# Router of the first six token tiles: float32 transposes on TensorE replaced by split float16 operands and the DMA crossbar

## The chip, the cores and the metric

The kernel runs on one core of a Trainium2 chip. The metric is the device time of one execution in microseconds (us). The core has TensorE (PE; its weight loads are shown as PEld), VectorE (DVE), ScalarE (ACT), GpSimd (POOL) and SyncE (SP), which here only issues DMAs. All of them run their own instruction streams and meet at semaphores.

## The reference

The input x is 4 sequences of 256 tokens with 256 features, in float32. `ln` is a layer norm without weights.

```python
a = attention(ln(x))                  # 16 heads of 128, causal, summed over the heads
x = x + ln(a)                         # the "mid" stream
h = ln(x)
logits = h @ router_weight.T + router_bias         # 64 experts
scores = softmax(logits); w, idx = top_k(scores, 8)
y = h * w.sum() + sum_k w[k] * expert_bias[idx[k]]
out = x + ln(y)
```

The experts are bias rows only, so the expert part of a token is a 64-long row of chosen weights times the 64x256 matrix of expert biases.

## The kernel before

The 1024 tokens are 8 tiles of 128. Attention is 64 units (`UNITS`): unit U is head U % 16 of sequence U // 16. Every float32 operand of attention is split in two float16 parts (`_hi`, and `_lo` = the rest), and a product is three matmuls (hi·hi, hi·lo, lo·hi; `SPLIT`, or `SPLIT_CHUNKS` with two halves of the 256 features).

The order of each engine is written out by hand. In pass U of the loop, PE issues `scores(U+1)` (L863, L866), `project_qk(U+2)` (L890), `add_head(U-2)` (L944), half of a `project_v` (L908), then the steps that `FINISH_FROM` puts there, then `values(U-1)` (L926, L930). Below, "pass U" is the stretch from the first L863 matmul of `scores(U+1)` to the next such matmul. DVE in the same pass: `invert_sums(U)` (L732), `sums_low(U-2)` (L724), `negate_scores(U+1)` (L696, L698), in odd passes `values_low` (L686), then the finishing steps, then `queries_keys_low(U+2)` (L717), then the few steps of `STEPS_AT_END`. The next pass of PE cannot begin before that L717, since `scores(U+2)` reads its `qk_lo`. POOL normalises the softmax of one unit in a pass (L395, L397), makes its high part (L404) and its low part (L406, 128x384), and then does its finishing steps. For units 15 to 61 (`CROSSBAR`), SP waits for L406 and issues one DMA transpose of `probs` into `pT` (L287, six blocks of 128x128 float16), which PE reads in `values(U)` at the end of pass U+1.

A token tile e is finished (norm, router, mix, norm) once its sequence's attention is summed. `FINISH_FROM` gives for tiles 0 to 5 the pass F from which the steps are laid into the loops, at distances from F that each engine's `STEPS` holds; tiles 6 and 7 are finished after the last unit. Per tile, in the order of the data:

- DVE norm of the attention (distance 2, 3), POOL residual (3), DVE statistics of mid (4) and `norm mid` h_sb (5, L279).
- PE `turn mid` (4): two float32 transposes of x_mid (L836); ACT copies them out of PSUM (5, L458).
- PE `route` (5): float32 matmuls with the centred router weights (L843); DVE `logits` (6, L614) multiplies by the deviation and adds the bias; `top` and `strike` at the end of pass 6 (L623, L626).
- DVE `choose` (7, L631: 64 columns, from `struck` and `expo`, both in SBUF) and `sum top` (L636); PE `turn chosen` (7, L848); ACT copy (8, L467); PE `mix` (8, L851: float32, 64 rows by 256 columns); DVE `mix` (9, L641), `mix stats` and `mix moments` (10).
- POOL `mix rstd` (11), `norm mix` (12, L363 and L366), `output` (13, L370), then SP stores the tile (14).

The prediction's other names: `inverse_deviation` is POOL's pair L272 and L274; `keep_busy` are PE transposes of the identity in the tail.

Of the kernel before, what the change touches and what calls it, by code (L numbers as in the profile page):

```python
# [49 lines left out]
FINISH_FROM = {0: 16, 1: 24, 2: 32, 3: 40, 4: 48, 5: 54}  # L50
# [33 lines left out]
def layer_kernel(nc, x, weights, router_w, router_b, expert_b, out):  # L84
# [3 lines left out]
    with ExitStack() as ctx:  # L88
# [36 lines left out]
        rw_mid = sb("rw_mid", [P, KD, EXPERTS], F32)  # L125
        averager = sb("averager", [P, P], F32)
        rb_sb = sb("rb_sb", [P, EXPERTS], F32)
        eb_sb = sb("eb_sb", [EXPERTS, D], F32)
# [20 lines left out]
        chosenT = [sb(f"chosenT{i}", [P, P], F32) for i in lanes]  # L149
        y_sb = [sb(f"y_sb{i}", [P, D], F32) for i in lanes]  # L150
# [29 lines left out]
        pT_landed = [sem(f"pT_landed{s}") for s in range(2)]  # L180
        out_stored = sem("out_stored")
# [26 lines left out]
        midT_ready = sem("midT_ready")  # L208
        expo_ready = sem("expo_ready")
# [15 lines left out]
        h_ready = sem("h_ready")  # L225
        logit_biased = sem("logit_biased")
# [55 lines left out]
        def _(sp):  # L282
# [6 lines left out]

            def store(e):  # L290
                sp.wait_ge(out_ready, e + 1)
                sp.dma_start(out_dram[:, e, :], out_sb[:, e, :]).then_inc(out_stored, 16)
# [3 lines left out]
            for h in range(HEADS):  # L296
# [10 lines left out]
                if b == B:  # L307
                    sp.dma_start(rw_sb[:, :, :], router_w).then_inc(small_loaded, 16)
                    sp.dma_start(rb_sb[:, :], router_b).then_inc(small_loaded, 16)
                    sp.dma_start(eb_sb[:, :], expert_b).then_inc(small_loaded, 16)  # L310
            stores = {first + 14: e for e, first in FINISH_FROM.items()}
            for U in CROSSBAR:
                turn_on_crossbar(U)
                if U in stores:
                    store(stores[U])
            for e in range(TILES):
                if FINISH_FROM.get(e, UNITS) + 14 not in CROSSBAR:
                    store(e)
# [3 lines left out]
        def _(pool):  # L322
# [20 lines left out]
            def finish(e, step):  # L343
# [7 lines left out]
                if step == "mid rstd":  # L351
                    inverse_deviation(pool, "mid", lane, EPS, 1.0, e + 1)
                if step == "mix eps":
                    pool.wait_ge(consts_ready, 2)
                    pool.wait_ge(expo_ready, e + 1)
                    nc.gpsimd.tensor_scalar(mix_eps[lane][:, :], expo_sum[lane][:, :], expo_sum[lane][:, 0:1], EPS,
# [11 lines left out]
                if step == "output":  # L368
# [3 lines left out]

            STEPS = {2: ("attn rstd",), 3: ("residual",), 4: ("mid rstd",), 7: ("mix eps",), 11: ("mix rstd",),
                     12: ("norm mix",), 13: ("output",)}
# [61 lines left out]
        def _(act):  # L436
# [17 lines left out]
            def finish(e, step):  # L454
                lane = lane_of(e)
                if step == "copy mid":
                    act.wait_ge(mid_turned, e + 1)
# [7 lines left out]
                if step == "copy chosen":  # L465
                    act.wait_ge(chosen_turned, e + 1)
# [68 lines left out]
            for U in range(1, LATER):  # L535
# [8 lines left out]
                vo_high(U + 5)  # L544
            for U in range(LATER, UNITS):
# [19 lines left out]
        def _(dve):  # L565
# [25 lines left out]
            def finish(e, step):  # L591
# [73 lines left out]
                if step == "output":  # L665
# [7 lines left out]
                     5: ("norm mid",), 6: ("logits", "negate max"), 7: ("choose", "sum top"), 9: ("mix",),  # L673
                     10: ("mix stats", "mix moments")}
            STEPS_AT_END = {6: ("top", "strike")}

            def centre_router():
                dve.wait_ge(small_loaded, 16 * 3)
                dve.wait_ge(router_averaged, 1)
                for c in range(KD):  # L680
                    nc.vector.tensor_tensor(rw_mid[:, c, :], rw_sb[:, c, :], aux_ps[0][:, D:D + EXPERTS],
                                            ALU.subtract).then_inc(router_centred, 1)

# [97 lines left out]
            for U in range(LATER, UNITS):  # L781
# [7 lines left out]
                elif U % 2 and U > LATER + 1:  # L789
                    values_low(U // 2)  # L790
                for e, step in finish_steps(STEPS, U):
# [6 lines left out]
            finish(5, "mix stats")  # L798
            finish(5, "mix moments")
# [242 lines left out]
```

## Time and profile before

| | us |
|---|---|
| median of three runs | 281.64 (281.02 to 282.39) |
| the profiled execution, its own time | 284.02 |
| its span, first to last instruction | 282.2 |
| PE busy in the span | 265.4 (94%) |
| DVE / POOL / ACT busy | 205.6 / 194.6 / 164.5 |
| mean granted clock of TensorE | 0.985 |

The views used are: the page's busy times and 40 slices; busy time by stretch, where each stretch is one pass; the timelines of PE, DVE, POOL and SP inside single passes; the instructions of one line; and the waits. In a timeline row the first number is the start, the second the duration, both in us, then come engine, line, operation, what is written and read, the shapes, and in brackets the idle time before it with what ended it.

### The profile page before, as it was taken

To read this page: it belongs to the slowest core of one execution; us is meant where nothing else is said; L and a number is where in the kernel's file an instruction comes from. 1 tells how busy PE (TensorE), PEld (TensorE's weight loads), DVE (VectorE), ACT (ScalarE), POOL (GpSimd) and SP (SyncE) were. 2 spreads that over 40 slices of the span, in tenths; PEclk is the share of its full clock that TensorE was granted. 3 is DMA by queue.
4 is the path that set the end of the run, shared out by engine and by line. 5 is a ranking of instruction groups with operands and counts; after the bars stand their busy time and mean duration, and the time that the engine had idled before them with its cause. 6 is when DMAs were issued, how large, how long until landed. Compare 5 with 4: busy or idle time off the path is not lost.

```text
span 282.2 us, 7172 instructions
## 1 busy us (share of the span) xinstructions
PE 265.4 (94%) x2503; PEld 233.0 (83%) x2503; DVE 205.6 (73%) x687; ACT 164.5 (58%) x497; POOL 194.6 (69%) x365
## 2 busy tenths in 40 slices
PE   7987999999999999999999999999999999998762
PEld 7666988898989899899989898989889998996650
DVE  3889999998755667587757666767667766767674
ACT  3776877785756556556546665555656555666130
POOL 4199999964256865589766976698558977775262
PEclk9999999999999999999999999999999999999985
DMA  7996400000021222212322222222321232222001
GB/s 219 396 383 215 143 11 2 0 2 0 3 53 33 58 57 58 56 32 59 74 58 56 59 50 65 49 58 58 76 51 36 59 74 58 58 54 49 2 20 37
DMA packets 42563, 20.35 MB, mean 72 GB/s; under 512 B 38240, under 2 KB 40480, under 8 KB 42528
## 3 DMA queue, kind: packets, MB, share of 16 engines
q1 hardware_dynamic: 42528, 19.90, 27.4%
q8 instruction: 20, 0.33, 0.5%
q14 instruction: 15, 0.12, 0.2%
HBM read 9.60 MB, written 1.05 MB: 38 GB/s over the span
## 4 chain that ended last, share of the span: by engine, by line
PE 60%; POOL 17%; DVE 8%; DMA 5%; issue 4%; ACT 3%; SPq 0%; POOLq 0%; DVEq 0%; ACTq 0%
PE qk_ps L890 19%; PE v_ps L908 10%; PE o_ps L944 9%; PE z_ps L926 6%; PE s_ps L866 5%; DMA pT<-probs 3%; POOL expos L397 3%; PE z_ps L930 3%; PE s_ps L863 3%; POOL expos L395 2%; POOL w_lo L387 2%; DMA w_raw<-in_weights_dram 2%; POOL probs L406 2%; POOL w_hi L381 2%; PE pT_ps L944 2%
## 5 line engine op out<-in xcount | busy, mean ns | idle before, releaser
L495 ACT ACTIVATE qk_hi<-qk_ps 128x512 f16<-128x512 f32 x63 | 37.3, 593 | 50.7 <-PE qk_ps L890 50.7
L890 PE MATMUL qk_ps<-xT_hi,w_hi 128*128 128x256 f16 x252 | 61.9, 273 | 0.2
L890 PE MATMUL qk_ps<-xT_lo,w_hi 128*128 128x256 f16 x252 | 61.8, 273 | 0.0
L395 POOL TENSOR_SCALAR expos<-expos,inv_sum 128x128 f32<-128x128 f32 x63 | 24.1, 383 | 47.2 <-DVE inv_sum L732 46.2
L717 DVE SCALAR_TENSOR_TENSOR qk_lo<-qk_ps,qk_hi 128x512 f16<-128x512 f32 x63 | 43.5, 690 | 15.1 <-ACT qk_hi L495 13.7
L724 DVE SCALAR_TENSOR_TENSOR z_lo<-z_ps,z_hi 128x256 f16<-128x256 f32 x64 | 27.1, 424 | 35.5 <-ACT z_hi L508 35.4
L890 PE MATMUL qk_ps<-xT_hi,w_lo 128*128 128x256 f16 x252 | 48.1, 273 | 0.0
L406 POOL TENSOR_TENSOR probs<-expos,probs 128x384 f16<-128x384 f32 x47 | 43.0, 915 | 4.0
L508 ACT ACTIVATE z_hi<-z_ps 128x256 f16<-128x256 f32 x64 | 24.5, 384 | 30.0 <-PE z_ps L930 29.7
L944 PE MATMUL o_ps<-w_hi,z_hi 128*128 128x256 f16 x112 | 30.6, 273 | 2.6 <-DVE z_lo L724 2.6
L908 PE MATMUL v_ps<-w_hi,xT_hi 128*128 128x256 f16 x128 | 31.4, 273 | 0.4 <-DVE w_lo L568 0.4
L488 ACT ACTIVATE expos<-neg_scores,neg_max 128x256 f32<-128x256 f32 x64 | 31.7, 495 | 0.0
L397 POOL TENSOR_SCALAR expos<-expos,inv_sum 128x256 f32<-128x256 f32 x63 | 31.6, 502 | 0.0
L908 PE MATMUL v_ps<-w_lo,xT_hi 128*128 128x256 f16 x128 | 31.4, 273 | 0.0
L944 PE MATMUL o_ps<-w_lo,z_hi 128*128 128x256 f16 x112 | 30.5, 273 | 0.0
L944 PE MATMUL o_ps<-w_hi,z_lo 128*128 128x256 f16 x112 | 30.5, 273 | 0.0
L486 ACT ACTIVATE expos<-neg_scores,neg_max 128x128 f32<-128x128 f32 x64 | 25.2, 394 | 4.2 <-DVE neg_max L698 4.0
L890 PEld LDWEIGHTS qk_ps<-xT_hi,w_hi 128*128 128x128 f16 x252 | 24.7, 98 | 3.3 <-issue 0.3
L890 PEld LDWEIGHTS qk_ps<-xT_hi,w_lo 128*128 128x128 f16 x252 | 24.7, 98 | 2.8
L890 PEld LDWEIGHTS qk_ps<-xT_lo,w_hi 128*128 128x128 f16 x252 | 24.7, 98 | 2.8
L698 DVE CUSTOM_DVE_ANT_0 neg_scores<-s_ps,mask 128x256 f32<-128x256 f32 x64 | 26.9, 420 | 0.0
L404 POOL CAST probs<-expos 128x384 f16<-128x384 f32 x47 | 23.7, 504 | 3.0
(166 smaller groups left out, 725.7 us busy)
## 6 DMA issues: line engine op xcount, KB each, us to landing
w_raw<-in_weights_dram SPq DMA_DIRECT2D x16, 512.0 KB, 7.1
out_dram<-out_sb SPq DMA_DIRECT2D x8, 128.0 KB, 2.0
x_sb<-in_x_dram SPq DMA_DIRECT2D x3, 256.0 KB, 8.4
pT<-probs SPq DMA_TRANSPOSE x47, 2.8
x_sb<-in_x_dram SPq DMA_DIRECT2D x2, 128.0 KB, 2.1
rw_sb<-in_router_w_dram SPq DMA_DIRECT2D x1, 64.0 KB, 8.5
eb_sb<-in_expert_b_dram SPq DMA_DIRECT2D x1, 64.0 KB, 9.2
rb_sb<-in_router_b_dram SPq DMA_DIRECT2D x1, 32.0 KB, 8.3
```

The lines of the kernel that those rows point to most:

```text
L395: nc.gpsimd.tensor_scalar(expos[:, s, 0:P], expos[:, s, 0:P], inv_sum[:, s, 0:1], P_SCALE, ALU.mult, ALU.mult)
L397: nc.gpsimd.tensor_scalar(expos[:, s, P:PCOLS], expos[:, s, P:PCOLS], inv_sum[:, s, 1:2], P_SCALE, ALU.mult, ALU.mult).then_inc(probs_scal ...
L406: nc.gpsimd.tensor_tensor(probs[:, s, PCOLS:2 * PCOLS], expos[:, s, :], probs[:, s, 0:PCOLS], ALU.subtract).then_inc(probs_split, 1)
L486: nc.scalar.activation(expos[:, s, 0:P], neg_scores[:, s, 0:P], ACT.Exp, bias=neg_max[:, s, 0:1], scale=-1.0, accum_out=row_sum[:, s, 0:1])
L488: nc.scalar.activation(expos[:, s, P:PCOLS], neg_scores[:, s, P:PCOLS], ACT.Exp, bias=neg_max[:, s, 1:2], scale=-1.0, accum_out=row_sum[:, ...
L495: nc.scalar.activation(qk_hi[:, U % 2, :], qk_bank(U)[:, :], ACT.Copy, scale=QKV_DOWN).then_inc(qk_hi_done, 1)
L698: nc.vector.tensor_tensor_reduce(neg_scores[:, s, P:PCOLS], s_ps[:, P:PCOLS], mask[:, :], -S_SCALE, HUGE, ALU.add, ALU.min, neg_max[:, s, ...
L717: nc.vector.scalar_tensor_tensor(out=qk_lo[:, U % 2, :], in0=qk_bank(U)[:, :], scalar=QKV_DOWN, in1=qk_hi[:, U % 2, :], op0=ALU.mult, op1= ...
L724: nc.vector.scalar_tensor_tensor(out=z_lo[:, U % 2, :], in0=z_ps[:, 0:SEQ], scalar=Z_DOWN, in1=z_hi[:, U % 2, :], op0=ALU.mult, op1=ALU.su ...
L890: last = nc.tensor.matmul(qk_bank(U)[:, part * SEQ:(part + 1) * SEQ], w[i][:, h, base + c * P:base + (c + 1) * P], xT[j][:, c, b * SEQ:(b ...
L908: last = nc.tensor.matmul(v_ps[G % 2][:, a * 2 * DH:(a + 1) * 2 * DH], xT[i][:, c, first:first + P], w[j][:, h:h + 2, VW + c * P:VW + (c + ...
L944: last = nc.tensor.matmul(o_bank(b, a), z[i][:, s, a * P:(a + 1) * P], w[j][:, h, OW:OW + D], start=first, stop=(h == HEADS - 1 and n == 2 ...
```

## The change

For tiles 0 to 5 the router and the mix get their operands in another way:

- `h_sb` is computed at 8 times its value (`X_SCALE`; POOL's `mid rstd` and `mix eps` carry the factor). ACT writes its float16 high part (`h high`, distance 6), DVE the rest (`h low`, 6), side by side in `h_parts` (128x512 float16). SP transposes them by one DMA (`turn_mid`, 6, ahead of that pass's transpose of `probs`). The two PE transposes and the ACT copy of 128x256 are gone.
- `route` (7, was 5) is six float16 matmuls with 64 moving columns, with the router weights split once in high and low parts. `logits` is now at 8, `choose` at 9.
- The chosen weights are split likewise (`chosen high` ACT, `chosen low` DVE, 10) and turned by one DMA of 128x128 (`turn_chosen`, 10). The PE transpose and ACT's copy of it are gone. `mix` (11, was 8) is two float16 matmuls of 256 columns.
- The later steps move by two or three passes: DVE `mix` 12, `mix stats` 13; POOL `mix rstd` 13, `norm mix` 14, `output` 15; store 16. Tile 5 starts at pass 50 instead of 54, and its `mix stats`, `mix moments`, `mix rstd` and `norm mix` move from behind the loops into them.
- One more load (the expert biases again, for partitions 64 to 127) and a one-off split of router weights and biases (ACT before pass 16, DVE in pass 17).

Tiles 6 and 7 keep the float32 path. Cut to its core:

```diff
-FINISH_FROM = {0: 16, 1: 24, 2: 32, 3: 40, 4: 48, 5: 54}
+FINISH_FROM = {0: 16, 1: 24, 2: 32, 3: 40, 4: 48, 5: 50}
+TURN_MID, TURN_CHOSEN, STORE = 6, 10, 16
@@ SyncE
+            def turn_mid(e):
+                sp.wait_ge(h_split, e + 1)
+                if e >= len(lanes):
+                    sp.wait_ge(logits_ready, e - len(lanes) + 1)
+                sp.dma_start_transpose(hT[lane][:, :, :, :].rearrange("p i c r -> p (i c) r"),
+                                       h_parts[lane][:, :]).then_inc(hT_landed[lane], 16)
+            def turn_chosen(e):
+                sp.wait_ge(chosen_split, e + 1)
...
+                sp.dma_start_transpose(partsT[lane][:, :].rearrange("p (c r) -> p c r", r=P),
+                                       chosen_parts[lane][:, :]).then_inc(partsT_landed[lane], 16)
+                    sp.dma_start(eb_sb[EXPERTS:2 * EXPERTS, :], expert_b).then_inc(small_loaded, 16)
+            for U in range(CROSSBAR[0], UNITS):
+                for e, first in FINISH_FROM.items():
+                    if U == first + TURN_MID: turn_mid(e)
+                    if U == first + TURN_CHOSEN: turn_chosen(e)
+                    if U == first + STORE: store(e)
+                if on_crossbar(U):
+                    turn_on_crossbar(U)
@@ GpSimd
-            STEPS = {..., 7: ("mix eps",), 11: ("mix rstd",), 12: ("norm mix",), 13: ("output",)}
+            STEPS = {..., 9: ("mix eps",), 13: ("mix rstd",), 14: ("norm mix",), 15: ("output",)}
-            finish(5, "mix rstd")
             finish(6, "attn rstd")
             finish(7, "attn rstd")
-            finish(5, "norm mix")
             finish(6, "mid rstd")
@@ ScalarE
+                if step == "h high":
+                    nc.scalar.activation(h_parts[lane][:, 0:D], h_sb[lane][:, :], ACT.Copy)
+                if step == "chosen high":
+                    nc.scalar.activation(chosen_parts[lane][:, 0:EXPERTS], chosen[lane][:, 0:EXPERTS], ACT.Copy)
-            STEPS = {5: ("copy mid",), 8: ("copy chosen",)}
-            STEPS_AT_END = {6: ("exponentials",)}
+            STEPS = {6: ("h high",), 10: ("chosen high",)}
+            STEPS_AT_END = {8: ("exponentials",)}
@@ VectorE
+                if step == "h low":
+                    nc.vector.tensor_tensor(h_parts[lane][:, D:2 * D], h_sb[lane][:, :],
+                                            h_parts[lane][:, 0:D], ALU.subtract).then_inc(h_split, 1)
+                if step == "chosen low":
+                    nc.vector.tensor_tensor(chosen_parts[lane][:, EXPERTS:2 * EXPERTS], chosen[lane][:, 0:EXPERTS],
+                                            chosen_parts[lane][:, 0:EXPERTS], ALU.subtract)
-                     5: ("norm mid",), 6: ("logits", "negate max"), 7: ("choose", "sum top"), 9: ("mix",),
-                     10: ("mix stats", "mix moments")}
-            STEPS_AT_END = {6: ("top", "strike")}
+                     5: ("norm mid",), 6: ("h low",), 8: ("logits", "negate max"), 9: ("choose", "sum top"),
+                     10: ("chosen low",), 12: ("mix",), 13: ("mix stats", "mix moments")}
+            STEPS_AT_END = {8: ("top", "strike")}
@@ TensorE
+                if step == "route":
+                    pe.wait_ge(hT_landed[lane], 16 * (e // len(lanes) + 1))
+                    for n, (i, j, c) in enumerate(SPLIT_CHUNKS):
+                        last = nc.tensor.matmul(aux[:, D:D + EXPERTS], hT[lane][:, i, c, :], rw[j][:, c, :],
+                                                start=(n == 0), stop=(n == 5))
+                if step == "mix":
+                    pe.wait_ge(partsT_landed[lane], 16 * (e // len(lanes) + 1))
+                    nc.tensor.matmul(aux[:, 0:D], partsT[lane][:, :], eb_hi[:, :], start=True, stop=False)
+                    nc.tensor.matmul(aux[:, 0:D], partsT[lane][0:EXPERTS, :], eb_lo[0:EXPERTS, :],
+                                     start=False, stop=True).then_inc(mix_ready, 1)
-            STEPS = {4: ("turn mid",), 5: ("route",), 7: ("turn chosen",), 8: ("mix",)}
+            STEPS = {7: ("route",), 11: ("mix",)}
```

## Rows read from the trace of the kernel before

**Rows 1.** The page: busy time of each engine, its share of the span, instructions.
```profile
PE 265.4 (94%) x2503; PEld 233.0 (83%) x2503; DVE 205.6 (73%) x687; ACT 164.5 (58%) x497; POOL 194.6 (69%) x365
```
**Rows 2.** Busy time by stretch, passes 20, 21, 23, 24, 25; the third last column is PEclk.
```profile
96.36:100.19 3.83, 3.83 (x41) 3.49 (x39) 2.35 (x9) 2.34 (x7) 2.86 (x7) 1.00 0.33 66
100.19:104.19 4.00, 4.00 (x43) 3.68 (x41) 2.76 (x9) 2.13 (x7) 2.42 (x5) 1.00 0.27 51
107.80:111.54 3.74, 3.74 (x41) 3.38 (x38) 3.33 (x12) 2.05 (x8) 2.52 (x5) 1.00 0.21 41
111.54:115.89 4.35, 4.35 (x42) 3.48 (x39) 1.84 (x8) 2.51 (x8) 2.82 (x6) 1.00 0.38 76
115.89:119.50 3.61, 3.61 (x40) 3.27 (x37) 2.76 (x9) 1.85 (x6) 1.68 (x3) 1.00 0.26 50
```
**Rows 3.** Timeline of PE at a pass's start: starts of neighbouring float16 matmuls.
```profile
130.55 0.22 PE L863 MATMUL s_ps<-qk_hi 128*128 128x128 f16 x1
130.60 0.22 PE L863 MATMUL s_ps<-qk_lo,qk_hi 128*128 128x128 f16 x1
...
130.72 0.27 PE L866 MATMUL s_ps<-qk_hi 128*128 128x256 f16 x1
130.82 0.27 PE L866 MATMUL s_ps<-qk_lo,qk_hi 128*128 128x256 f16 x1
```
**Rows 4.** Weight loads by line: float16 and float32; count, busy us, mean ns.
```profile
L863 PEld LDWEIGHTS s_ps<-qk_lo,qk_hi 128*128 128x128 f16 x64 | 6.3, 98 | 0.0
L843 PEld LDWEIGHTS aux_ps<-rw_mid,midT 128*128 128x128 f32 x24 | 3.2, 192 | 0.1
```
**Rows 5.** Timelines of DVE and POOL in pass 31, which starts at 138.24.
```profile
140.35 0.71 DVE L631 SCALAR_TENSOR_TENSOR chosen<-struck,expo 128x64 f32<-128x64 f32 x1
141.24 0.68 DVE L717 SCALAR_TENSOR_TENSOR qk_lo<-qk_ps,qk_hi 128x512 f16<-128x512 f32 x1
...
140.07 0.91 POOL L406 TENSOR_TENSOR probs<-expos,probs 128x384 f16<-128x384 f32 x1
```
**Rows 6.** Instructions by line, L631: duration in ns as min/median/max.
```profile
L631 DVE SCALAR_TENSOR_TENSOR chosen<-struck,expo x8: 226/706/712, 109.9 to 274.0; 128x64 f32<-128x64 f32 x8
```
**Rows 7.** Timeline of DVE in pass 57, 238.30 to 241.91: two finishing steps, then L717.
```profile
240.42 0.47 DVE L641 SCALAR_TENSOR_TENSOR y_sb<-h_sb,top_sum,aux_ps 128x256 f32<-128x256 f32 x1
240.81 0.41 DVE L279 TENSOR_SCALAR attn_n<-attn,mv_attn,rstd_attn 128x256 f32<-128x256 f32 x1
241.13 0.68 DVE L717 SCALAR_TENSOR_TENSOR qk_lo<-qk_ps,qk_hi 128x512 f16<-128x512 f32 x1
```
**Rows 8.** Timelines of DVE and POOL in pass 26, which starts at 119.50.
```profile
121.13 0.42 DVE L259 BATCH_NORM_STATS2 bn_mix<-y_sb 128x6 f32<-128x256 f32 x1
...
121.14 0.92 POOL L406 TENSOR_TENSOR probs<-expos,probs 128x384 f16<-128x384 f32 x1
```
**Rows 9.** The page's DMA issues (median us to landing), and the waits: us, times, longest.
```profile
pT<-probs SPq DMA_TRANSPOSE x47, 2.8
...
PEld z_ps L926 <- DMA pT<-probs: 1.9, 4, 0.6
```
**Rows 10.** Two neighbouring transposes: SP's issue ns, us to landing; PE's wait.
```profile
L287 SPq DMA_TRANSPOSE pT<-probs x2: 1211/1212/1212, 194.9 to 198.2; - x2
...
DMA to landing us min/median/max: 2.8/3.6/4.5
...
199.38 0.39 PE L926 MATMUL z_ps<-pT,v_hi 128*128 128x256 f16 x2 [0.31 <-DMA pT<-probs]
```
**Rows 11.** Timeline of the tail: tile 5's last norm on POOL, tiles 6 and 7 behind it.
```profile
269.82 0.18 DVE L264 BATCH_NORM_AGGREGATE mv_mid<-bn_mid 128x2 f32<-128x6 f32 x1
270.07 0.56 POOL L366 TENSOR_SCALAR y_n<-y_sb,rstd_mix,mix_shift 128x256 f32<-128x256 f32 x1
270.71 0.19 POOL L272 TENSOR_SCALAR var_mid<-mv_mid 128x1 f32<-128x1 f32 x1
...
272.49 0.28 DVE L614 SCALAR_TENSOR_TENSOR logit<-v_ps,rstd_mid,rb_sb 128x64 f32<-128x64 f32 x1 [0.38 <-POOL rstd_mid L274]
```

More of the change, by code:

```diff
@@ L180, in layer_kernel @@
         pT_landed = [sem(f"pT_landed{s}") for s in range(2)]
+        hT_landed = [sem(f"hT_landed{i}") for i in lanes]
+        partsT_landed = [sem(f"partsT_landed{i}") for i in lanes]
         out_stored = sem("out_stored")
@@ L225, in layer_kernel @@
         h_ready = sem("h_ready")
+        experts_split = sem("experts_split")
+        h_split = sem("h_split")
+        chosen_split = sem("chosen_split")
         logit_biased = sem("logit_biased")
@@ L351, in finish @@
                 if step == "mid rstd":
-                    inverse_deviation(pool, "mid", lane, EPS, 1.0, e + 1)
+                    inverse_deviation(pool, "mid", lane, EPS, X_SCALE ** -2 if e < INSIDE else 1.0, e + 1)
                 if step == "mix eps":
@@ L371, in finish @@
                                             ALU.add).then_inc(out_ready, 1)
-            STEPS = {2: ("attn rstd",), 3: ("residual",), 4: ("mid rstd",), 7: ("mix eps",), 11: ("mix rstd",),
-                     12: ("norm mix",), 13: ("output",)}
+            STEPS = {2: ("attn rstd",), 3: ("residual",), 4: ("mid rstd",), 9: ("mix eps",), 13: ("mix rstd",),
+                     14: ("norm mix",), 15: ("output",)}
             def weights(h):
@@ L609, in finish @@
                     normalised(dve, "mid", lane, h_sb[lane][:, :], x_mid[lane][:, :], e + 1, h_ready)
-                if step == "logits":
+                if step == "h low":
+                    dve.wait_ge(h_high, e + 1)
+                    nc.vector.tensor_tensor(h_parts[lane][:, D:2 * D], h_sb[lane][:, :], h_parts[lane][:, 0:D],
+                                            ALU.subtract).then_inc(h_split, 1)
+                if step == "chosen low":
+                    dve.wait_ge(chosen_high, e + 1)
+                    nc.vector.tensor_tensor(chosen_parts[lane][:, EXPERTS:2 * EXPERTS], chosen[lane][:, 0:EXPERTS],
+                                            chosen_parts[lane][:, 0:EXPERTS], ALU.subtract).then_inc(chosen_split, 1)
+                if step == "logits":
+                    dve.wait_ge(logits_ready, e + 1)
+                    nc.vector.scalar_tensor_tensor(out=logit[lane][:, :], in0=aux_of(e)[:, D:D + EXPERTS],
+                                                   scalar=1.0 / (X_SCALE * W_SCALE), in1=rb_sb[:, :], op0=ALU.mult,
+                                                   op1=ALU.add).then_inc(logit_biased, 1)
+                if step == "logits of mid":
                     _, _, _, rstd = norm_of[f"mid{lane}"]
@@ L797, in _ @@
             sums_low(UNITS - 2)
-            finish(5, "mix stats")
-            finish(5, "mix moments")
             sums_low(UNITS - 1)
@@ L803, in _ @@
                             (7, "residual"), (6, "mid moments"), (7, "mid stats"), (7, "mid moments"),
-                            (6, "logits"), (6, "negate max"), (7, "logits"), (6, "top"), (7, "negate max"),
+                            (6, "logits of mid"), (6, "negate max"), (7, "logits of mid"), (6, "top"), (7, "negate max"),
                             (7, "top"), (6, "strike"), (6, "choose"), (7, "strike"), (7, "choose"),
@@ L848, in finish, with mixed_by, routed_by @@
                     nc.tensor.transpose(aux[:, 320:320 + P], chosen[lane][:, :], ident[:, :]).then_inc(chosen_turned, 1)
-                if step == "mix":
-                    pe.wait_ge(chosenT_ready, e + 1)
-                    nc.tensor.matmul(aux[:, 0:D], chosenT[lane][0:EXPERTS, :], eb_sb[:, :],
+                if step == "mix chosen":
+                    pe.wait_ge(chosenT_ready, e - INSIDE + 1)
+                    nc.tensor.matmul(aux[:, 0:D], chosenT[lane][0:EXPERTS, :], eb_sb[0:EXPERTS, :],
                                      start=True, stop=True).then_inc(mix_ready, 1)
-            STEPS = {4: ("turn mid",), 5: ("route",), 7: ("turn chosen",), 8: ("mix",)}
+            STEPS = {7: ("route",), 11: ("mix",)}
+            def mixed_by(U):
+                return sum(1 for first in FINISH_FROM.values() if first + 11 < U)
+            def routed_by(U):
+                return sum(1 for first in FINISH_FROM.values() if first + 7 <= U)
             def scores(U):
@@ L1004, in _ @@
                 keep_busy(4)
-            for step in ("route", "turn chosen", "mix"):
+            for step in ("route mid", "turn chosen", "mix chosen"):
                 for e in (6, 7):
```

77 lines of the change are left out of this document (61 added, 16 removed).

## The prediction

> **What bounds the kernel now.** I read the page's busy times first: PE is busy 94% of the span, DVE 73%, POOL 69% [rows 1]. Shares do not say what a cut is worth, so next I cut the span at the first matmul of each `scores` and asked for the busy times of single passes. A pass without finishing work on PE takes 3.61 us with PE busy for all of it at a granted clock of 1.00 [rows 2]. That is what its matmuls need: neighbouring float16 matmuls start 0.11 us apart at 256 columns and 0.055 apart at 128 [rows 3], and 30 of the first with 6 of the second make 3.63. So PE's instruction stream sets the pace, and each finishing step on PE lengthens its pass: `turn mid` to 3.83 (+0.22), `route` to 4.00 (+0.39), `turn chosen` to 3.74 (+0.12), `mix` to 4.35 (+0.74) [rows 2]. What has to be watched is how near the others are. DVE's L717 ends a pass's work for PE. In pass 57 it ended 3.51 after the pass's start and the pass still took 3.61 [rows 7]; in pass 31 it ended at 3.68 and the next pass began at 3.73 [rows 5]. So PE is held as soon as L717 ends later than about 3.56.
>
> **PE's own work.** Removed: 0.22 + 0.39 + 0.12 for six tiles, 4.4 us. `mix` is removed six times too, but tile 5's lies in pass 62, behind the last `project_qk`, where PE waits for the softmax of unit 63; I count five, 3.7 us. Together 8.1. Added: `mix` is two float16 matmuls of 256 columns, 2 x 0.11 = 0.22. `route` is six matmuls with 64 columns, a size not in the trace. From below: half of the 128-column spacing, 6 x 0.027 = 0.16. From above: the duration of a float16 weight load, 6 x 0.098 = 0.59 [rows 4]. I take 6 x 0.055 = 0.33, the row it is nearest to: with a load per matmul the spacing goes down to 0.055 [rows 3], and the four float32 loads and matmuls of the old `route`, also 64 columns, came 0.39 / 4 = 0.098 apart while their loads take 0.192 [rows 2, 4], about twice the float16 load, as the spacing is about twice 0.055. That says that loads pace such matmuls. Added: 6 x 0.55 = 3.3. Net on PE: -4.8 us.
>
> The Trainium skill, "TensorE: Matmul & The Clock Gate", section Back-to-back issue gap, gives about 81 ns for sustained pairs of load and matmul at 128 columns; the trace has 55 ns for that pair [rows 3], so the measurement decides. By the page `route` would cost at least 0.49 and the net would be 1 us smaller.
>
> **What held nothing before and is late now.** The long passes hid DVE work, and the new places give DVE its work in passes that PE leaves at 3.61. Step by step, by the DVE rows (an instruction starts some 0.08 before the end of the one before it; `v_lo` ends at 2.2 in odd passes [rows 5]):
> - Distance 9, `choose`. L631 alone takes 0.23, mostly 0.71 [rows 6]: in pass 31 it ends 0.08 after POOL's L406 [rows 5]. L717 then ends at 3.68. The pass was 3.73 because of `turn chosen`; without that it is still 3.73. Cost 0.12 for tiles 0 to 3; tiles 4 and 5 have the other tile's `route` or `mix` in the pass. 0.5 us.
> - Distance 13, which is the next tile's distance 5: `mix stats` 0.42, moments 0.18, `norm mid` 0.41 behind `v_lo` [rows 7, 8, 11] end at about 3.1, L717 at 3.68. 0.12 in passes 29, 37, 45.
> - Passes 52 and 53, where tiles 3, 4 and 5 meet. 52: `mix` 0.47, and statistics and moments of two tiles, 1.2, from 1.5 on: L717 ends at 3.67, 0.1. 53: statistics, moments and two norms behind `v_lo`: L717 ends at 4.0, 0.45.
> - Distance 6, `h low`, and 10, `chosen low`: both have two SBUF inputs, as L631. In an even pass DVE is free at 1.6 after the start and L406 starts at 1.64 [rows 8]. If DVE is first, `h low` takes 0.47 (L641's columns [rows 7]), `chosen low` 0.23, L717 is on time, and L406 is late by up to 0.3. If L406 is first, they end at 2.6 to 2.9; only where `chosen low` has the next tile's statistics behind it (passes 26, 34, 42, 50) does L717 slip, to 3.8: 0.25 each. I take DVE first, by the order of the starts.
>
> Sum +1.4, bounds 0 and 3. The one-off splits (ACT 0.6 us before pass 16, DVE in pass 17) lie beside a DVE slot of 1 us and count as nothing to 0.1. The extra load of 64 KB is one of SP's issues ahead of weights that are used many passes later: nothing. The Trainium skill, "SBUF — State Buffer", section Who interferes with whom, says that a DVE instruction with two SBUF inputs contends with one of GpSimd that reads SBUF, and that issue order decides who blocks. L631 agrees. By that rule alone the twelve new subtractions may go either way: between 0 and 1.0 us of the sum.
>
> **The crossbar.** SP waits for `h_split` ahead of the transpose of `probs`. Normally L406 ends 2.6 after the pass's start [rows 8], the transpose lands 2.8 later [rows 9], at 5.4, and PE reads it at the end of the next pass, 2 x 3.61 - 0.49 = 6.73 (0.49 are the six matmuls of `values`): slack 1.35. `h low` is done at 2.0 and SP's issue takes 1.21 for six blocks [rows 10], for four between 0.8 and 1.21: SP is free at 2.9 to 3.2, where L406 is now late anyway. If `h low` is blocked, SP is free at 3.8 to 4.1, the landing at 6.9, and PE reads at 7.06 because `route` lies in between. `chosen low` with one block is done earlier. So 0, up to 0.3 us per tile from above. Overlapping transposes do not slow each other: the one issued at 198.18 landed after 2.8 us although its neighbour, issued at 194.86, was in flight until 199.3 [rows 10].
>
> That neighbour is the second matter. Nine of the 47 landings take 4.2 to 4.6 us instead of 2.8; the slack is 1.35, so PE is held 0.35 or more where nothing else stretches the passes. Five of them held PE, 1.4 us in all, four long enough to be listed [rows 9, 10]. The others fell where `route` or `mix` gave slack. With 2.5 us less of such stretching and with later issues at distance 6 I expect about 2.2: +0.8, bounds -1.4 and +2.5.
>
> **The tail.** Tile 5's `norm mix` now runs inside POOL's loop. Before, mid's moments of tile 6 are there at 270.00, but POOL is in L366 until 270.63 and L272 starts at 270.71; the logits of tile 7 come at 272.49 behind the second of these pairs [rows 11]. All after that is a chain. -0.65, bounds 0 and -1.3 (the clock falls in the last slices, and an earlier chain may escape or meet it).
>
> **Sum.** -8.1 + 3.3 + 1.4 + 0.8 - 0.65 = -3.25 us. On the profiled execution, 284.0 us with a span of 282.2, that is 280.8 and 279.0. Its own time is 2.4 above the median, of which 1.8 lies outside its span; I take the difference over to the median: 281.64 - 3.25 = 278.4.
>
> **Rivals.**
> 1. Transposes hold PE; the other side. If a transpose queued behind another starts only when that one has landed, `probs` at distance 6 is issued at 2.0 + 2.8 = 4.8 and lands at 7.6 against 7.06, 0.5 per tile, and at distance 10 at 1.8 + 2.8, landing at 7.4 against 6.95, 0.45 per tile: 5.7 us in all, and 278.4 + 5.7 = 284.1. It decides from 0.27 us of wait per new transpose (3.25 / 12). For it: nothing in the trace has a transpose queued directly behind another. Against it: the overlapping pair [rows 10]. Chance 0.08.
> 2. DVE becomes the bound. All subtractions lose to L406, the passes with three tiles cost double, and late landings fall on bare passes: +1.2 + 1.7 over the sum, so 281.3, no change. For it: L631 was blocked in most tiles [rows 6]. Chance 0.15.
> 3. It does not do what it says: `route` is paced by the full load, 0.59, and float16 `mix` saves less. Then 1.6 to 2 us of the 4.8 go: 280.2, faster by about 0.5%. Chance 0.07.
> 4. More than I forecast: DVE's added work finds gaps (0.4 instead of 1.4), late landings stay at 1.4 or vanish, and the tail keeps its clock: 276.3 and below. Chance 0.15.
> 5. The forecast, 276.7 to 280.2: chance 0.55.
>
> **How the numbers follow.** Predicted 278.4. The range must leave out no more than 2 in 10: rival 1 (0.08) lies above it, rival 2 within, and a third of rival 4 (0.05), where every bound falls together, below; 275.9 to 281.4. A measurement of this kernel can tell about 0.5% from no change, 1.4 us, so faster means below 280.2. Faster: 0.55 + 0.15 + half of rivals 3 = 0.74, with a few hundredths from rival 2: 0.76. Same: the rest of 2 and 3 and a part of 1, 0.16. Slower 0.08.
>
> **What would show each step.** Busy time by pass: passes at distance 4 and 5 at 3.61 (or 3.73 at 5), distance 7 at 3.94, distance 11 at 3.83, distance 9 at 3.73. `route` matmuls 0.055 apart. L717's end beyond 3.56 in passes 29, 37, 45, 53, and nowhere else but distance 9. `h low` about 0.47 against 1.0 if blocked; L406 longer than 0.92 where DVE went first. The transposes' time to landing, still 2.8 with three neighbours in flight, and PE's waits for DMA near 2.2 us. Tile 6's L272 right behind its moments in the tail. I am wrong if PE waits for `pT` or `hT` in most tiles, or if many passes at 3.61 turn into 3.8.

## The result and the profile after

The changed kernel takes 280.5 us in the median (278.7 to 281.2, 19 runs) beside 282.1 (281.0 to 282.9, 19 runs) of the kernel before on the same chip: ratio 0.9937, 95% interval 0.9923 to 0.9952, so 1.8 us less (1.3 to 2.2). Measured again in another session it was 0.995 (0.992 to 0.998). I had forecast 3.25 us less. The direction holds and the time lies inside the range; about 1.4 us of the gain did not come.

The page's busy times and the same cut by passes as in [rows 2] (columns: stretch, its length, then busy time and count of PE, PEld, DVE, ACT, POOL, then PEclk, DMA share, GB/s); passes 20, 23, 25, 27, 31 and 53:

```profile
PE 260.4 (94%) x2497; PEld 229.2 (82%) x2497; DVE 209.9 (76%) x701; ACT 164.6 (59%) x499; POOL 194.5 (70%) x365
...
95.08:98.69 3.61, 3.61 (x39) 3.27 (x37) 2.35 (x10) 2.34 (x7) 2.98 (x6) 1.00 0.29 57
105.91:110.16 4.25, 3.96 (x45) 3.50 (x43) 2.50 (x9) 1.85 (x6) 2.72 (x6) 1.00 0.78 81
113.77:117.50 3.73, 3.73 (x40) 3.27 (x37) 3.33 (x12) 2.05 (x8) 2.50 (x5) 1.00 0.14 26
121.26:125.31 4.05, 4.05 (x40) 3.39 (x39) 3.22 (x10) 1.85 (x6) 3.58 (x7) 1.00 0.28 57
136.24:140.02 3.78, 3.78 (x45) 3.44 (x43) 2.49 (x9) 1.85 (x6) 2.94 (x6) 1.00 0.29 56
218.69:223.06 4.37, 3.79 (x38) 3.27 (x37) 3.82 (x14) 2.40 (x8) 3.95 (x9) 1.00 0.16 32
```

PE is 5 us less busy than in [rows 1]. Passes at distance 4 and 5 are back at 3.61. A pass with `route` now takes 3.78 (31), one with `mix` 4.05 (27), one with `choose` 3.73 (25), as before. In two of these rows PE's busy time is shorter than the pass, so something else held it: pass 23 (a landing) and pass 53 (DVE).

What `route` and `mix` cost is in PE's timeline; the third row is PEld, the bracket is idle time and what ended it:

```profile
139.35 0.19 PE L922 MATMUL aux_ps<-rw_hi,hT 128*128 128x64 f16 x1
139.38 0.19 PE L922 MATMUL aux_ps<-rw_lo,hT 128*128 128x64 f16 x1
...
124.59 0.09 PEld L932 LDWEIGHTS aux_ps<-eb_lo,partsT 64*128 64x128 f16 x1 [0.21 <-issue]
...
124.39 0.27 PE L931 MATMUL aux_ps<-eb_hi,partsT 128*128 128x256 f16 x1
124.59 0.28 PE L932 MATMUL aux_ps<-eb_lo,partsT 64*128 64x256 f16 x1
124.80 0.39 PE L1028 MATMUL z_ps<-pT,v_hi 128*128 128x256 f16 x2
```

Matmuls with 64 columns start 0.03 apart, so `route` costs 0.17, near my bound from below. The second matmul of `mix` starts 0.20 behind the first, and the next one 0.21 behind it, not 0.11: the load of the 64-row weights starts 0.20 behind the matmul ahead of it, and the next load 0.21 behind that. A load of 128 rows behind one of 128 rows comes 0.11 ahead of its own matmul. `mix` costs 0.43.

Pass 53 in DVE's timeline, with POOL's row beside it:

```profile
221.26 0.82 DVE L301 TENSOR_SCALAR h_sb<-x_mid,mv_mid,rstd_mid 128x256 f32<-128x256 f32 x1
222.01 0.40 DVE L301 TENSOR_SCALAR attn_n<-attn,mv_attn,rstd_attn 128x256 f32<-128x256 f32 x1
222.33 0.67 DVE L794 SCALAR_TENSOR_TENSOR qk_lo<-qk_ps,qk_hi 128x512 f16<-128x512 f32 x1
...
221.02 0.91 POOL L452 TENSOR_TENSOR probs<-expos,probs 128x384 f16<-128x384 f32 x1
```

The first norm takes 0.82 instead of 0.40, ending 0.15 after POOL's L452; `qk_lo` ends 4.31 us into the pass.

Now the landings. The waits of PE in the changed kernel (total us, times, longest), then SP's transposes around pass 22, and PE's row at the end of pass 23:

```profile
PEld aux_ps L932 <- issue: 1.3, 6, 0.2
PEld z_ps L1028 <- DMA pT<-probs: 1.2, 3, 0.5
PE z_ps L1028 <- DMA pT<-probs: 0.7, 2, 0.4
...
104.26 1.19 SPq L318 DMA_TRANSPOSE hT<-h_parts  x1
105.54 4.17 SPq L309 DMA_TRANSPOSE pT<-probs  x2
...
109.66 0.39 PE L1028 MATMUL z_ps<-pT,v_hi 128*128 128x256 f16 x2 [0.29 <-DMA pT<-probs]
```

Pass 22 starts at 102.30. SP is busy with `hT` until 105.45, so `probs` goes out at 3.24 in the pass, not 2.6. That transpose landed after 4.1 us instead of 2.8. The DMA rows of 106.8 to 108.2 show what else ran in that time (packets, MB, and their time as a share of 16 engines in that stretch):

```profile
q1 hardware_dynamic: 496, 0.13, 157.9%
q8 instruction: 1, 0.02, 5.1%
```

Queue q8 brings instructions in blocks of 16 KB: 20 in the span. That they are PE's is inferred from the count (PE has 2497 matmuls and as many loads, 250 to a block) and from shift_12 and shift_24 below, which move them. The two traces of this kernel that I have show the landings of units 22, 35, 38, 42 and 58 at 4.1 to 4.4 us (and 18 in the second), and in each a q8 block starts 1.3 to 2.4 us behind SP's issue. The Trainium skill, "Runtime: NRT & Kernel Launch", section Instruction fetch mechanics, says that instructions come in blocks of 16 KB, 256 instructions, and that crossing a block is mostly hidden. The size agrees. That it is hidden is true for PE's own stream: passes 16, 36 and 46 have a block in them and take 3.61 or 3.62. The transpose beside it pays 1.3 to 1.6 us.

A block near a transpose is needed for a late landing but doesn't make one by itself. In the 18 traces of this study all 117 landings of `probs` after more than 3.8 us have a block that starts 0.8 to 2.7 us behind the issue; but of the 128 blocks that start 2.1 to 2.4 behind it, only 68 made the landing late. Unit 18 shows the race: with a block 2.31 behind the issue it landed after 2.8 us, and in the second trace, with one 2.24 behind, after 4.35. The packets show what is late. A block is one packet that takes 0.9 to 1.7 us (5.1% of 16 engines over 1.4 us, above, is 1.1 us on one engine). A transpose of `probs` ends with 32 packets of 4 bytes. For unit 35, issued at 153.55, 30 of them have run by 155.84; the block runs from 155.93 to 156.87, and the last two start with its end. The rows are the stretches 155.60:156.00, 155.95:156.84 and 156.84:156.95:

```profile
DMA packets 118, 0.04 MB, mean 98 GB/s; under 512 B 117, under 2 KB 117, under 8 KB 117
DMA packets 0, 0.00 MB, mean 0 GB/s; under 512 B 0, under 2 KB 0, under 8 KB 0
DMA packets 2, 0.00 MB, mean 0 GB/s; under 512 B 2, under 2 KB 2, under 8 KB 2
```

The tail, POOL's and DVE's rows that answer to [rows 11]:

```profile
266.02 0.18 DVE L286 BATCH_NORM_AGGREGATE mv_mid<-bn_mid 128x2 f32<-128x6 f32 x1
...
266.36 0.19 POOL L294 TENSOR_SCALAR var_mid<-mv_mid 128x1 f32<-128x1 f32 x1 [0.85 <-DVE mv_mid L286]
266.63 0.55 POOL L296 TENSOR_TENSOR rstd_mid<-var_mid,minus_half 128x1 f32<-128x1 f32 x1
```

POOL is free and waits for tile 6's moments, as forecast.

### The profile page after: what moved, and what is told of

It reads as the page before. It is cut to its first block, busy times and chain, and to the rows that moved or that the text cites. A ratio compares the mean times of both kernels' runs of the same rounds, so it can differ in the third digit from the quotient of the medians.

```text
span 277.8 us, 7200 instructions
## 1 busy us (share of the span) xinstructions
PE 260.4 (94%) x2497; PEld 229.2 (82%) x2497; DVE 209.9 (76%) x701; ACT 164.6 (59%) x499; POOL 194.5 (70%) x365
## 4 chain that ended last, share of the span: by engine, by line
PE 65%; POOL 11%; DVE 10%; DMA 6%; ACT 3%; issue 3%; SPq 2%; POOLq 0%; DVEq 0%; ACTq 0%
PE qk_ps L992 21%; PE v_ps L1010 11%; PE o_ps L1046 10%; PE z_ps L1028 6%; PE s_ps L968 5%; DMA pT<-probs 5%; PE s_ps L965 3%; PE z_ps L1032 3%; POOL expos L443 2%; POOL w_lo L433 2%; POOL w_hi L427 2%; POOL w_raw L425 2%; DMA w_raw<-in_weights_dram 1%; PE pT_ps L1046 1%; POOL expos L441 1%
## 5 line engine op out<-in xcount | busy, mean ns | idle before, releaser
L441 POOL TENSOR_SCALAR expos<-expos,inv_sum 128x128 f32<-128x128 f32 x63 | 23.4, 371 | 42.7 <-DVE inv_sum L809 41.2
L452 POOL TENSOR_TENSOR probs<-expos,probs 128x384 f16<-128x384 f32 x47 | 43.7, 930 | 4.0
```

The source lines that it names most:

```text
L441: nc.gpsimd.tensor_scalar(expos[:, s, 0:P], expos[:, s, 0:P], inv_sum[:, s, 0:1], P_SCALE, ALU.mult, ALU.mult)
L452: nc.gpsimd.tensor_tensor(probs[:, s, PCOLS:2 * PCOLS], expos[:, s, :], probs[:, s, 0:PCOLS], ALU.subtract).then_inc(probs_split, 1)
```

## The experiments

For traces I use one measure throughout: the loop, from the first matmul of `scores(17)` to that of `scores(63)`. It leaves out the start, which varies by 1 us between executions, and the tail. Each expectation explains its own letters for its theories.

**The kernel before, again.** A control: how far one trace may be from another.

> The kernel before, unchanged, for a second trace and for the spread between executions. The profiled execution on which the prediction rested had a span of 282.2, while the median of the timed ones implies one near 280.3 (282.1 less the 1.8 outside the span). Theory A (late landings): the pass loop is the variable part; this trace has under 0.7 us of PE time held by late transposes of probs (1.4 in the first trace) and passes 16 to 62 take 174.5 to 175. Theory B (head): passes 16 to 62 take 175.5 as before and the first scores matmul starts near 10.6 instead of 11.3 us. Ratio 1.000 by both, within 0.002.

Measured 0.9993 (0.997 to 1.001). Its trace has a loop of 175.27 us, the one before had 175.52; the spans are 280.8 and 282.2. The profiled execution on which I predicted was a long one. Of the 1.4 us between the spans 0.25 lie in the loop, 0.5 ahead of it and 0.7 in the tail. Theory A had expected a loop of 174.5 to 175 and missed; theory B had the earlier start (10.76 instead of 11.29) and the loop's length.

**The mix matmul with 128 rows (full_rows).**

```
-nc.tensor.matmul(aux[:, 0:D], partsT[lane][0:EXPERTS, :], eb_lo[0:EXPERTS, :], ...)
+nc.tensor.matmul(aux[:, 0:D], partsT[lane][:, :], eb_lo[:, :], ...)
```

> The changed kernel with the second matmul of mix at 128 rows (all of partsT against all of eb_lo, which holds the biases in both halves) instead of 64. In the changed kernel that load of 64 rows starts only after the matmul before it (0.21 us of idle), and mix stretches its pass by 0.43 instead of 0.22. If the missing overlap comes from the 64 rows: passes 27, 35, 43, 51, 59 and 61 shorten by 0.21 each, 1.3 us, ratio to the kernel before 0.989. Rival (the switch from one accumulation to the next costs it, whatever the rows): nothing, 0.9937.

```profile
124.86 0.27 PE L931 MATMUL aux_ps<-eb_hi,partsT 128*128 128x256 f16 x1
124.97 0.27 PE L932 MATMUL aux_ps<-eb_lo,partsT 128*128 128x256 f16 x1
125.08 0.38 PE L1028 MATMUL z_ps<-pT,v_hi 128*128 128x256 f16 x2
...
PEld z_ps L1028 <- DMA pT<-probs: 4.1, 7, 1.0
```

Ratio 0.9915 (0.989 to 0.995); in a later session 0.9934 (0.991 to 0.996). The matmuls of this kernel's rows are 0.11 apart and its mix passes take 3.83: the 64 rows did cost 0.21 six times, 1.26 us. The median gained only some 0.5 us (error 0.7). In the traces the waits for `pT` grew from 1.2 to 4.1 us, more than what the passes gave. An edit that touches neither SP nor the crossbar changed what landings cost.

**Tiles in pairs.** Tiles 1 and 3 moved next to 0 and 2, so that steps of two tiles share passes.

```
-FINISH_FROM = {0: 16, 1: 24, 2: 32, 3: 40, 4: 48, 5: 50}
+FINISH_FROM = {0: 16, 1: 18, 2: 32, 3: 34, 4: 48, 5: 50}
```

> The changed kernel with FINISH_FROM 16, 18, 32, 34, 48, 50, so that both tiles of a sequence run two passes apart and choose and mix stats fall into passes that route or mix stretches anyway. Theory (DVE holds PE by the late end of the qk_lo subtraction, 0.11 in four choose passes, 0.09 in three mix stats passes, 0.09 and 0.76 in passes 52 and 53): these 1.6 us go except for 0.1 to 0.4 where route hides only 0.17: about -1.3, ratio 0.989. Rival (the gain is eaten by the transposes that then lie closer together, or POOL gets late): between 0 and -0.4, ratio 0.992 to 0.994.

Measured 0.9991 (0.997 to 1.001): all of the gain gone, the expectation missed. The holds moved instead of vanishing (pass 21: `h_sb` 1.00 and `attn_n` behind it, 4.09), and ten waits of PEld for `pT` make 5.0 us.

**Without the twelve new transposes (no_turns).** Left out: both new transposes of each tile; `hT` and `partsT` hold zeros, all else stays.

> Leaves out the twelve DMA transposes of h_parts and chosen_parts (PE multiplies zeros instead of them; it waits for the subtractions). Everything else as in the changed kernel. Theory A (the new transposes delay those of probs, which then land late more often or with less slack): 1.0 us or more faster than the changed kernel, ratio 0.990 or less, and the issue of the probs transposes in passes at distance 6 and 10 back at 2.6 to 2.7 us after the start of the pass. Rival (the transposes cost nothing; what is missing in the change lies in PE, DVE or the head): within 0.3 us of the changed kernel, ratio 0.993 to 0.995.

Measured 0.9899 (0.987 to 0.993), about 1.1 us under the changed kernel with an error of 0.8. By the medians the transposes cost something, either by standing ahead of `probs` on SP or by being there. The trace doesn't show it: `probs` goes out at 2.5 to 2.7 again at distance 6 and 10 up to pass 50, yet the loop is 172.71 us beside 172.63 and 173.09 of the changed kernel, and units 22, 35, 38 and 42 land late without any new transpose. The next runs were to tell these apart.

**New transposes behind probs.** First the changed kernel again, then with SP's order turned round (behind), then that with 128 rows (behind_full), and then without VectorE's two subtractions per tile (behind_no_low; left out: the low halves of h and of the chosen weights, which are zero).

```
-    (turn_mid(e), turn_chosen(e) of this U)
     if on_crossbar(U):
         turn_on_crossbar(U)
+    (turn_mid(e), turn_chosen(e) of this U)
```

> The changed kernel once more, as the neighbour of the other three. Its deterministic terms are known from its trace; what varies is how long TensorE is held in values (L1028) by a probs transpose that landed late: 1.18 us in the trace at hand. Theory A (the new transposes stand ahead of the probs transpose on SP and push its issue from 2.6 to 3.2 us in the pass, so that slack falls by 0.6 us and an instruction fetch catches it): late units again among those whose pass has a new transpose (22, 26, 34, 38, 42, 54, 56, 58), held 1 to 4 us; ratio 0.993 to 0.995. Theory B (fetches hit wherever they fall, the order on SP doesn't matter): late units spread over all passes.

> Both new transposes of a tile are issued by SP behind the probs transpose of the same pass, not ahead of it. The probs transpose then goes out at 2.6 us in the pass again, and hT is issued near 3.8 and lands near 6.2, that is 2.6 us into the next pass, before the route at 3.1. Theory A: the late landings at units 22, 38, 42 and 58 go or hold TensorE 0.6 us less each; 0.7 to 1.2 us under the changed kernel, ratio 0.989 to 0.991. Theory B: the same time as the changed kernel, 0.9935 to 0.995. If route then waits for hT, passes 23, 31, 39, 47, 55, 57 get longer and it loses 1 us or more: 0.997.

> The order of the run before, and the second mix matmul with 128 rows instead of 64. The mix passes go from 4.04 to 3.83 us (six of them, one in the last passes), so 1.0 to 1.2 us less than the run before it, whatever theory holds there: ratio 0.985 to 0.987 under theory A, 0.990 under theory B.

> The run before, and VectorE's two subtractions per tile (h low 0.42 us, chosen low 0.39 us) left out; the low halves of h and of the chosen weights are zero instead, transposes and matmuls stay. This prices VectorE's share alone. By the passes of the changed kernel it takes away the lengthening of passes 29, 37, 45 and 52 (0.09 each), 26 (0.15) and part of 53 (0.76): 0.7 to 1.2 us, ratio 0.982 to 0.984. If VectorE's extra work costs nothing on the path, the ratio is that of the run before.

Measured 0.995 (0.992 to 0.998), 1.0006 (0.999 to 1.002), 0.9954 (0.994 to 0.997), 0.9947 (0.993 to 0.997). The order alone loses 1.6 us (error 0.9) where I expected a gain of 1: theory A of these texts, as a remedy, fell. The reason stands in PE's timeline of behind, pass 23:

```profile
110.69 0.19 PE L923 MATMUL aux_ps<-rw_hi,hT 128*128 128x64 f16 x1 [0.67 <-DMA hT<-h_parts]
```

`hT` now goes out at 4.0 us of pass 22 and would land 2.8 into pass 23, where `route` wants it at 2.94. With an instruction block beside it (unit 22, and tile 2's in pass 39) it needs 3.4 us instead of 2.4, and PE waits at `route`; tiles 2 and 4's `mix` likewise (3.5 instead of 2.3). The wait was not taken away, it changed hands. The 128 rows are worth 1.5 us here (error 0.7), beside 1.3 by the passes. VectorE's subtractions are worth 0.2 us, within the error of 0.7: my 0.7 to 1.2 was a miss. Passes 29, 37, 45, 52 and 53 keep their length without them (3.71, 3.71, 3.70, 3.70, 4.39); only pass 26 falls, from 3.77 to 3.62.

**No landing can hold PE (the still pair).** `values` reads a constant tile for units 15 to 61 and waits for nothing; all transposes run as before. Left out: the attention weights of those units.

```
-pe.wait_ge(pT_landed[s], 16 * slot_count(U))
+src = pT_still[:, :] if on_crossbar(U) else pT[:, s, :]
```

> The kernel before, but TensorE's values (L926, L930) read a constant tile (64.0) for units 15 to 61 and wait for no probs transpose; all 47 transposes still run into pT, so the queue, SP and the fetches stay as they are. A late landing can't hold TensorE here. Left out: the attention weights of those units. What it gains on the kernel before is what late landings cost that kernel in an execution of middle length. Theory C (late landings cost both kernels, the changed one more, since its SP issues later in twelve passes): 1.0 to 1.5 us less than before, ratio 0.995 to 0.9965. Rival D (the missing gain is on VectorE or TensorE themselves): the same, 0.995 to 0.9965, since before's own trace has 1.1 to 1.3 us of it.

> The same edit on the changed kernel; the new transposes and their waits stay. Theory C: the pair differs by what I had predicted without late landings, 3.5 to 4 us (ratio of this to before_still 0.986 to 0.9875), so ratio to before 0.982 to 0.984: 2.5 to 3.5 us under the changed kernel. Rival D: the pair differs by 1.5 to 2 us, as the two kernels do, ratio to before 0.989 to 0.9905.

> full_rows once more beside these two, for a narrower interval: 0.9915 again within 0.002. Under theory C it keeps 2.5 to 3.5 us of held time on top of what the still pair shows; under rival D no more than 1.5 us.

| | ratio to before | 95% | loop in the trace, us |
|---|---|---|---|
| before_still | 0.9973 | 0.996 to 0.999 | 174.12 |
| after_still | 0.9860 | 0.984 to 0.988 | 171.50 |

This splits the result. With landings out of the way the change is worth 0.9860 / 0.9973 = 0.989, 3.2 us (2.4 to 3.9). Landings cost the kernel before 0.8 us (0.3 to 1.2) and the changed one (0.9937 - 0.9860) x 282, 2.2 us (1.4 to 2.9). So 1.4 us, with an error of about 0.9, of what the engines gained went to landings: theory C by the medians. The expectations' ranges were both missed, as 0.9860 lies between C's 0.982 to 0.984 and D's 0.989 to 0.9905; the pair's 3.2 us is nearer C. The traces don't show the 1.4: their loops are 1.4 and 1.2 us longer than the still one before, and 1.1 and 1.6 after. The transposes themselves are as late as ever in after_still, only nobody waits:

```profile
DMA to landing us min/median/max: 2.7/2.8/4.5
```

**SP free before probs is ready (early_low).** On full_rows; both splits half a pass earlier:

```
 ACT  -STEPS = {6: ("h high",), 10: ("chosen high",)}
      +STEPS_AT_END = {5: ("h high",), 8: ("exponentials",), 9: ("chosen high",)}
 DVE  +STEPS_FIRST = {6: ("h low",), 10: ("chosen low",)}   (behind invert_sums)
```

> On full_rows: ScalarE's and VectorE's two splits per tile move half a pass ahead (high halves behind the exponentials of the pass before, low halves first in the pass, as scalar_tensor_tensor), so SP issues a tile's new transpose near 0.8 us of the pass instead of 1.9 and is free again at 2.0, before the probs transpose at 2.6. Theory E (the changed kernel loses its 1.5 us extra in late landings because the new transposes, standing just ahead on SP, push twelve probs transposes 0.65 us later; behind them they hit route and mix instead): probs slack 1.35 in all passes, held time back near the 0.8 us of the kernel before; 0.7 to 1.5 us under full_rows, ratio 0.987 to 0.990. Rival F (more transposes in the queue alone make the fetches and so the landings late, wherever they are issued): the ratio of full_rows, 0.992 to 0.993.

> The run before, with values reading the constant tile for units 15 to 61 and waiting for no probs transpose (left out: the attention weights of those units). The gap between it and early_low is what late landings still cost there: 0.5 to 1.0 us under theory E, 2 us or more under rival F. Itself 1.0 us under after_still, for the 128 rows: ratio 0.982 to 0.984.

> early_low with tile 3 begun at unit 38 instead of 40, so that its mix stats no longer meet norm mid of tile 4 and norm attn of tile 5 in pass 53 (4.38 us in the changed kernel). Pass 53 near 3.85, pass 45 at 3.61, pass 51 up by 0.1: 0.3 to 0.6 us under early_low, ratio 0.985 to 0.988; no gain if the pass is held by something else than VectorE.

Measured 0.9876 (0.985 to 0.991), 0.9807 (0.978 to 0.984) and 0.9879 (0.986 to 0.990). early_low is the fastest whole kernel of this study, 278.8 us beside 282.4: 3.5 us under the kernel before and about 1.8 under the changed one. Its loop is 171.76 us, that of its still form 170.08, so landings hold PE for 1.7 us, and by the medians 1.9 (error 1.2); full_rows had 173.94 and 174.03, against about 170.2 that its passes sum to without holds, 3.7. Half of the held time went, not all: theory E is right in direction and wrong in size, as `probs` still goes out at 2.84 in pass 22. Why, in SP's, POOL's and DVE's rows of early_low (the pass starts at 103.25):

```profile
103.91 1.19 SPq L318 DMA_TRANSPOSE hT<-h_parts  x1
106.09 4.57 SPq L309 DMA_TRANSPOSE pT<-probs  x2
...
103.41 0.62 POOL L441 TENSOR_SCALAR expos<-expos,inv_sum 128x128 f32<-128x128 f32 x1 [1.21 <-DVE inv_sum L813]
...
103.45 0.43 DVE L669 SCALAR_TENSOR_TENSOR h_parts<-h_sb,h_parts 128x256 f16<-128x256 f32 x1
```

SP is no longer in the way, but `h low` holds POOL's scaling up (0.62 instead of 0.37). Tile 3 begun two passes earlier brought nothing: pass 53 falls to 3.61, and pass 54 rises to 4.73, since POOL did two tiles' variances ahead of the scaling of `probs` in pass 53 (L441 at 2.41 instead of 0.16). VectorE's hold was the first in the row, not the only one.

**Only the place of the fetches moved (shift_12, shift_24).** The changed kernel with 12 or 24 matmuls of 64 columns ahead of the router's average in unit 15.

```
+for n in range(12):
+    nc.tensor.matmul(aux_ps[0][:, D:D + EXPERTS], w_hi[:, 0, 0:P], w_hi[:, 0, P:P + EXPERTS], ...)
```

> The changed kernel with 12 more 64-column matmuls on TensorE just ahead of the router's average (unit 15), whose result is overwritten; nothing else. Each is a load and a matmul, so everything behind lies 24 instructions further on in TensorE's code: its instruction fetches (one in 256 instructions, every 11 to 14 us) start about 1.1 us earlier against the passes. The matmuls cost 0.4 us once. Theory G (which probs transposes land late is set by where the fetches fall): the late units are no longer 18, 22, 35, 38, 42 and 58 as in both traces of the changed kernel, at least three of them change, and the held time moves by up to 1.5 us either way: ratio 0.990 to 1.000. Rival H (late landings belong to those units, whose passes carry the change's new work): the same units, and the changed kernel's time plus 0.4 us, ratio 0.995 to 0.997.

> 24 such matmuls instead of 12: 48 instructions, fetches about 2.2 us earlier against the passes, cost 0.8 us once. Theory G: a third set of late units, ratio 0.991 to 1.002. Rival H: the same units as in the changed kernel, ratio 0.996 to 0.998.

Ratios 0.9956 (0.993 to 0.999) and 0.9986 (0.997 to 1.001). Units whose probs transpose took 4.0 us or more, and the loop:

```
changed kernel     22       35   38  42          58       172.63
again         18   22       35   38  42          58       173.09
shift_12      18   22   31  35   38              58  61   173.77
shift_24      18 21     31 34    38       51 54      61   174.70
```

Nothing behind unit 15 differs but the place in PE's code, and the added matmuls lie ahead of the loop. shift_12 loses one of the six units and takes two others, three changes as expected at the least. shift_24 keeps two of six units and takes six others, and its loop is 1.6 to 2.1 us longer:

```profile
PEld z_ps L1028 <- DMA pT<-probs: 4.5, 7, 0.9
PE z_ps L1028 <- DMA pT<-probs: 2.8, 5, 0.8
```

Theory G holds: which landings are late follows the fetches. Rival H, that they belong to the passes with the change's new work, falls with shift_24. What it means for a forecast is plain: the held time was 1.1 to 3.7 us in kernels whose passes are all but the same.

## Why the prediction was right and wrong

- PE's removed work, 8.1 us, and the passes at distance 4 and 5: right, 3.61. Added: `route` 6 x 0.17 instead of 6 x 0.33 (0.9 less than forecast), `mix` 6 x 0.43 instead of 6 x 0.22 (1.3 more). The prediction's "at least 0.49" did not follow, as the spacing behind it is one of 128 columns and `route` has 64. I priced `mix` by the spacing of matmuls with 128 rows [rows 3]; its second one has 64. The old `mix` (L851) has 64 rows too, and PEld's waits in the trace of before had the same idle time ahead of its load and ahead of the next load (L926), which I had passed over:

```profile
PEld z_ps L926 <- issue: 1.7, 5, 0.3
PEld aux_ps L851 <- issue: 1.2, 6, 0.2
```

  My bounds of `route` held; for `mix` I had given none.
- DVE's holds: 1.8 us instead of 1.4. Distance 9 (0.12) and passes 29, 37, 45, 52 (0.09) were right. Pass 53 was 0.76 instead of 0.45, because I let only instructions with two SBUF inputs meet POOL's L452, and a norm with one was stretched as well. `chosen low` lost to POOL once, in pass 26, 0.15, within my 0 to 1.0. The Trainium skill, "SBUF — State Buffer", section Who interferes with whom, names tensor_scalar among the operations that can take the shared ports; the 0.82 us row agrees, and the sum above lacked it.
- The loop without landings: forecast -3.4, measured 171.50 - 174.12 = -2.6, and the terms add up to it within 0.1: -8.1, +1.0 `route`, +2.6 `mix`, +1.8 DVE.
- The tail: from the first matmul of `scores(63)` to the end, at a mean granted clock of 0.985 25.13 us before and 24.57 after, and at 0.989 24.44 and 23.91 in the second traces of the two: -0.55, forecast -0.65.
- Transposes that queue: rival 1 did not come, the landings of `hT` and `partsT` take 2.4 and 2.2 us beside `probs` and had 2 us of slack. But SP's 1.2 us per issue does take 0.65 of slack from `probs` at distance 6, and at distance 10 `probs` goes out at 2.85 to 3.8 instead of 2.5 (passes 26, 34, 42, 50). I had seen the late issue at distance 6 and priced it at nothing by itself, which is right only where no fetch meets it, and had `chosen low` done earlier.
- Late landings: I forecast +0.8, from 1.4 to 2.2 held. The still pair gives +1.4 (error 0.9, so the 0.6 between them is within it), and -1.8 measured less the -2.6 and -0.55 of the traces would want +1.3. I had taken the held time of one execution for a property of the kernel. It depends on where the fetches fall, on which passes are bare, and on 0.65 of slack.
- So the steps that failed are two terms of the sum: `mix`, off by 1.3, which the passes and full_rows show, and late landings, off by about 0.6, which only the medians show. With DVE's 0.4 and the tail's 0.1, less the 0.9 that `route` gave back, they make 1.5 of the missing 1.4 us. No rival came whole: there was some of rival 2, landings on bare passes and a dearer pass 53, and of rival 3, a `mix` that saves less.
- The two traced executions of the changed kernel (279.6 us both) are short ones for its medians of 280.5 and 280.9, and the one of before was long. Their difference, 4.4 us, is no measure of the change. The prediction also counts the 1.8 us outside the span among the 2.4 by which its execution was long, but every execution has them (279.6 beside a span of 277.8); the median before has a span of about 280.

What stays open: what decides whether a block's packet or the transpose's last packets come first, why the landing is later than the block's own time explains, and how much of the held time in executions without a trace is from the same units. A probs transpose split in two, to land its parts earlier, was not tried: each issue takes SP 1.1 to 1.2 us whatever its size, so I estimate that the second half would have landed hardly sooner.

## What to carry to other kernels

Where a DMA's result is read with a slack of about its own scatter, price the scatter before counting on time freed elsewhere: shorter passes turn hidden late landings into waits. A kernel in which nobody can wait for that DMA, run beside both versions, splits such a term from the engines' work at once. And moving a queue's order round helps only if the transfer put last has the slack; measure both readers.

## What the hardware showed that I had not expected

- A float16 weight load of 64 rows behind one of 128, and the load of 128 behind it, start 0.20 to 0.21 us after the matmul ahead instead of beside it: 0.20 to 0.21 us per matmul, not 0.11; with 128 rows of the same data it is 0.11. The Trainium skill, "TensorE: Matmul & The Clock Gate", section Step-by-step: what each phase is for, says that loads are pulled ahead if row groups don't conflict or the background buffer is the target; here the load didn't move ahead.
- Float16 matmuls with 64 columns and a load each start 0.03 us apart.
- A 16 KB instruction block beside a crossbar transpose can make that land after 3.9 to 4.9 us instead of 2.8: where its one packet runs ahead of the transpose's last packets of 4 bytes (68 of 128 times at 2.1 to 2.4 us behind the issue), these wait for its end.
- SP is busy 1.1 to 1.2 us with the issue of a transpose, be it of six blocks (1.21), four (1.19) or one (1.12).
